# One recurrence step in another order: scores first, forward products and turned sums in two halves of four batches

**Profile.** One profiled execution on the slowest core, in us unless ns is written; L12 is line 12 of the kernel. 1 busy time (PEld: TensorE's weight loads), 2 busy tenths in 40 slices (PEclk: granted clock), 3 DMA queues, 4 the chain that ended last, 5 costly groups with the idle time before them and its releaser, 6 DMA issues. The chain is left out here.

```text
span 1812.7 us, 89093 instructions; the slowest of 8 cores (1798.3 to 1812.7 us)
## 1 busy us (share of the span) xinstructions
PE 1585.7 (87%) x38787; PEld 1038.6 (57%) x38787; DVE 666.4 (37%) x2411; ACT 488.0 (27%) x2122; POOL 488.4 (27%) x958
## 2 busy tenths in 40 slices
PE   5788646399999899999999999999999999999898
PEld 2555315156666666666666666666666666666632
DVE  6545466423233232332333323333232332332243
ACT  3234324122222222222222222222222222222154
POOL 0000221452423323324243232433333414231010
PEclk9789755599999999999999999999999999999989
DMA  1000001300000000000000000000000000000100
GB/s 31 1 1 2 5 2 45 62 9 8 9 9 8 9 8 10 8 9 8 10 8 10 7 10 8 9 10 8 10 8 10 8 9 8 8 8 8 27 1 12
DMA packets 50905, 19.77 MB, mean 11 GB/s; under 512 B 36742, under 2 KB 49110, under 8 KB 50518
## 3 DMA queue, kind: packets, MB, share of 16 engines
q1 hardware_dynamic: 49062, 13.51, 3.7%
q10 hardware_dynamic: 1456, 0.56, 0.2%
HBM read 7.98 MB, written 1.48 MB: 5 GB/s over the span
## 5 line engine op out<-in xcount | busy, mean ns | idle before, releaser
L1983 PE MATMUL rec_bank<-rec_state,rec_h_diag 128*4 128x128 f32 x7968 | 315.5, 273 | 20.1 <-issue 4.2
L2026 PE MATMUL rec_bank<-rec_state_turned,rec_y_diag 128*4 128x128 f32 x7936 | 278.6, 273 | 5.9 <-DVE rec_y_diag L1882 4.4
L1948 PE MATMUL rec_bank<-rec_c_own,rec_d_row 128*32 128x32 f32 (+8 forms) x4984 | 227.9, 270 | 20.6 <-DVE rec_d_row L1894 19.1
L1652 POOL COPY rec_h_cols<-rec_h_diag 128x16 f32<-128x16 f32 x248 | 52.3, 211 | 651.0 <-PE rec_bank L1993 651.0
L1983 PEld LDWEIGHTS rec_bank<-rec_state,rec_h_diag 128*4 128x4 f32 x7968 | 183.8, 85 | 71.3 <-ACT rec_h_diag L1781 58.3
L2026 PEld LDWEIGHTS rec_bank<-rec_state_turned,rec_y_diag 128*4 128x4 f32 x7936 | 167.7, 86 | 53.3 <-DVE rec_y_diag L1882 48.8
L1770 ACT ACTIVATE rec_h_row<-rec_bank 16x128 f32<-16x128 f32 x248 | 66.0, 266 | 440.9 <-PE rec_bank L2000 382.2
L1606 POOL TENSOR_TENSOR rec_c_own<-rec_c_raw,rec_sel_row 128x512 f32<-128x512 f32 (+3 forms) x240 | 173.8, 732 | 0.0
L1948 PEld LDWEIGHTS rec_bank<-rec_c_own,rec_d_row 128*32 128x32 f32 x4984 | 104.4, 108 | 82.2 <-DVE rec_d_row L1894 36.4
L1770 ACT ACTIVATE rec_y_row<-rec_bank 8x64 f32<-8x64 f32 x248 | 52.8, 213 | 354.4 <-PE rec_bank L2043 354.4
L1865 DVE SCALAR_TENSOR_TENSOR rec_om<-rec_h_diag,rec_tg 128x16 f32<-128x16 f32 x248 | 44.8, 181 | 224.6 <-ACT rec_tg L1783 224.6
(11 more groups left out here) (388 smaller groups left out, 2584.4 us busy)
## 6 DMA issues: line engine op xcount, KB each, us to landing
rec_d_rows<-rec_d_row SPq DMA_DIRECT2D x992, 2.0 KB
rec_y_rows<-rec_y_row SPq DMA_DIRECT2D x248, 2.0 KB
rec_h_rows<-rec_h_row SPq DMA_DIRECT2D x248, 8.0 KB
tab_gates_all<-between_gates_by_batch SPq DMA_DIRECT2D x8, 248.0 KB
tok_xin<-in_x_dram SPq DMA_DIRECT2D x2, 512.0 KB, 6.7
rec_ab_col<-between_ab SPq DMA_DIRECT2D x2, 512.0 KB
moe_wr<-in_L_ffn_W_dram SPq DMA_DIRECT2D x2, 512.0 KB
rec_c_raw<-between_c_windows SPq DMA_DIRECT2D x60, 8.0 KB
```

Source lines behind the costliest of these rows:

```text
L1948: mm = e.matmul(bank[q][grp(j), 32 * (k + lo):32 * (k + hi)], drow[:, t % 2, 32 * j:32 * j + 32], Cm[q][:, SLOTS[k] + lo:SLOTS[k] + hi, :] ...
L1983: mm = e.matmul(psP[low(g, 4), :], hdiag[:, own:own + 4], SM[now][:, hf, 2 * g + u, :], start=(g > 0 and hf == 0 and u == 0), stop=(hf == ...
L2026: e.matmul(psB[low(2 * hf + v, 4), :], ydiag[:, v, 4 * u:4 * u + 4], SMT[now][:, 2 * u + v, hf, :], start=(u == 0), stop=False)
```

**Old kernel.**

- time, median of 3 runs (us): 1810.96 (1804.82 to 1813.11)
- profiled execution, span of the slowest core (us): 1812.7
- spans of the 8 cores (us): 1798.3 to 1812.7
- TensorE matmul busy: 1585.7 us, 87%
- VectorE, ScalarE, GpSimd busy: 37%, 27%, 27%
- mean granted TensorE clock, core 1: 0.936

**Computes.**

```python
def _mlp(params, z):
    W0, W1, P0, P1 = params
    h = silu(z @ W0 + z @ P0)
    return h @ W1 + h @ P1

loss_fn = lambda params, kk, vv: jnp.mean((_mlp(params, kk) - vv) ** 2)

def step(carry, xs):
    cp, cm = carry
    k_t, v_t, q_t, a_t, th_t, e_t = xs
    g = jax.vmap(jax.grad(loss_fn))(cp, k_t, v_t)
    nm = m * e_t - th_t * g            # for every parameter
    np_ = p * (1.0 - a_t) + nm
    out_t = jax.vmap(_mlp, in_axes=(0, 0))(np_, q_t)
    return (np_, nm), out_t
```

**Patch.** The scores come before the forward products. The forward products and the turned sum are made for batches 0 to 3 and 4 to 7 apart, in banks of their own, in calls of 32 columns; v enters the turned sum. The y_now tile and its ScalarE copy go, and y_diag holds y a second time. The older part of the gradient is added in one piece after y's transpose. The four additions of the state's renewal follow the last VectorE operation of the step, and two of its turns use bank 7. Not shown: the tables that are laid out for this and the semaphore counts.

```diff
 # VectorE
-                    e.wait_ge(forward, t + 1)
-                    e.tensor_tensor(prow[:, :, :], psP.rearrange("p (m d) -> p m d", m=2), ab_row[:, :, t].unsqueeze(2).to_broadcast([128, 2, D]), ALU.mult).then_inc(rowed, 1)
+                    for o in range(2):
+                        e.wait_ge(forward, 2 * t + o + 1)
+                        e.tensor_tensor(prow[o][:, :, :], psP[o].rearrange("p (m d) -> p m d", m=2), ab_row[:, o, :, t].unsqueeze(2).to_broadcast([128, 2, D]),
+                                        ALU.mult).then_inc(rowed, 1)
...
-                    e.wait_ge(y_ready, t + 1)
-                    e.tensor_tensor(ap(ydiag, 0, [YSTEP, 4], [20, 2]), psY.rearrange("p (j u s) -> p j u s", j=4, u=2)[:, :, :, 0],
-                                    ab_col[:, :, t].rearrange("p (j u) -> p j u", u=2), ALU.mult).then_inc(y_spread, 1)
+                    for o in range(2):
+                        e.wait_ge(y_ready, 2 * t + o + 1)
+                        e.tensor_tensor(ap(ydiag, 2 * YSIDE * (t % 2) + YSTEP * (4 * o + 1) - 1, [YSTEP, 4], [YSIDE, 2]),
+                                        psY[o].rearrange("p (b s) -> p b s", s=2)[:, :, 0].unsqueeze(2).to_broadcast([128, 4, 2]),
+                                        ap(ab_col, 4 * TP * o + t, [TP, 4], [TP - 1 - t, 2]), ALU.mult).then_inc(y_spread, 1)
...
-                    if j == 1:
-                        add_terms(n, 3)
+                    if j in (1, 2):
+                        add_terms(n, 2 * j - 2)
+                        add_terms(n, 2 * j - 1)
 # TensorE
+                    def add_predictions(o):
+                        if o == 0:
+                            e.wait_ge(weighed, t + 1)
+                            landed(e, y_in, Y_DMA, t)
+                        else:
+                            e.wait_ge(rowed, 2 * t + 2)
+                        for g in QUAD:
+                            e.matmul(psY[o][grp(g), :], vrow[c % 2][:, D * i:D * i + D][:, part(g)], sel_v[:, B * o:B * o + B], start=True, stop=False)
+                        for g in QUAD:
+                            e.matmul(psY[o][grp(g), :], Yrow[:, part(g)], scm[:, B * o:B * o + B], start=False, stop=False)
+                        if o == 0:
+                            e.wait_ge(rowed, 2 * t + 1)
+                        for v in range(2):
+                            for g in QUAD:
+                                mm = e.matmul(psY[o][grp(g), :], prow[o][:, v, part(g)], sel_st[:, :], start=False, stop=(v == 1))
+                        mm.then_inc(y_ready, 1)
...
+                    for f in range(2):
+                        for g in QUAD:
+                            mm = e.matmul(psSc[grp(g), :], Hcol[:, f, 2 * g:2 * g + 2, :].rearrange("p b k -> p (b k)"),
+                                          ap(hdiag, HSTEP * f, [2 * HSTEP, B], [1, 2]), start=(f == 0), stop=(f == 1))
+                    mm.then_inc(scored, 1)
...
+                    for o in range(2):
+                        for hf in range(2):
+                            for g in QUAD:
+                                own = HSTEP * (2 * (4 * o + g) + hf)
+                                mm = e.matmul(psP[o][low(g, 2), :], hdiag[:, own:own + 2], SM[now][:, hf, 4 * o + g, :], start=(hf == 0), stop=(hf == 1))
+                        mm.then_inc(forward, 1)
...
-                    e.matmul(psP[low(0, 12), :], v_at[:, :], vrow[c % 2][:, D * i:D * i + 2 * D], start=True, stop=False)
...
+                    add_predictions(0)
                     if t < L:
...
-                        e.transpose(psH, ap(hdiag, 0, [HSTEP, 2 * B]), ident[:, :]).then_inc(h_turned, 1)
+                        e.transpose(psH, hdiag[:, :].rearrange("p (n s) -> p n s", s=2)[:, :, 0], ident[:, :]).then_inc(h_turned, 1)
                         e.wait_ge(sloped, t + 1)
                         e.transpose(psSp, hsp[:, :], ident[:, :]).then_inc(turned, 1)
-                    for o in halves:
-                        e.matmul(psY[o, :], Yrow[:, :], scm[:, :], start=True, stop=False)
-                    e.wait_ge(rowed, t + 1)
-                    for v in range(2):
-                        for o in halves:
-                            mm = e.matmul(psY[o, :], prow[:, v, :], sel_st[:, :], start=False, stop=(v == 1))
-                    mm.then_inc(y_ready, 1)
-                    if last > 1:
-                        add_gradient(t - 1, 1, min(last, LATER))
+                    add_predictions(1)
...
                     for u in QUAD:
+                        if u % 2 == 0:
+                            e.wait_ge(y_spread, 2 * t + u // 2 + 1)
...
-                    if last > LATER:
-                        add_gradient(t - 1, LATER, last)
+                    if last > 1:
+                        add_gradient(t - 1, 1, last)
```

More of the change, by code:

```diff
@@ L1472, in recurrent_layer @@
     QUAD = range(4)
-    HSTEP = 6
-    YSTEP = 5
-    LATER = 7
+    HSTEP = 2
+    YSTEP, YSIDE = 4, 36
     AHEAD = 7
@@ L1509, in recurrent_layer @@
         scm, scb = sb("sc", [128, 2 * B]), sb("sc_back", [128, B])
-        prow, ydiag, yrow, drow = sb("pred_rows", [128, 2, D]), sb("y_diag", [128, 2, 20]), sb("y_row", [B, 2, D]), sb("d_row", [128, 2, 128])
+        prow, ydiag, yrow, drow = [sb(f"pred_rows{w}", [128, 2, D]) for w in range(2)], sb("y_diag", [128, 2, 2 * YSIDE]), sb("y_row", [B, 2, D]), sb("d_row", [128, 2, 128])
         O = sb("outputs", [D, B, L])
         bank = S.banks()
-        psP, psB = bank[2][:, 0:128], bank[2][:, 128:256]
-        psY, psSc, psScb = bank[6][:, 0:16], bank[6][:, 16:32], bank[6][:, 32:40]
+        psP, psB = [bank[2 + w][:, 0:128] for w in range(2)], bank[2][:, 128:256]
+        psY, psSc, psScb = (bank[6][:, 0:B], bank[3][:, 128:128 + B]), bank[6][:, 16:32], bank[6][:, 32:40]
         psH, psYr, psSp = bank[7][0:2 * B, 0:HALF], bank[7][0:B, 128:256], bank[7][:, 256:384]
-        spare = bank[3:6]
-        TERMS = ((0, 0, 0, 0), (1, 0, 1, 0), (2, 0, 2, 0), (0, 1, 0, 1), (1, 1, 1, 1), (3, 0, 2, 1), (2, 1, 0, 0), (3, 1, 1, 0))
-        TURNS = ((0, 0, 2), (0, 1, 0), (1, 0, 1), (1, 1, 2))
+        spare = bank[4:6]
+        TURNS = ((0, 0, 7), (0, 1, 4), (1, 0, 5), (1, 1, 7))
         sem = S.sem
@@ L1528, in recurrent_layer @@
         turned, slope_in, h_turned, h_out = sem("slope_turned"), sem("slope_rows_copied"), sem("h_turned"), sem("h_row_copied")
-        y_ready, y_spread, y_set, y_kept, read_out = (sem(n) for n in ("y_ready", "y_spread", "y_set", "y_kept", "read_out"))
+        y_ready, y_spread, y_kept, read_out = (sem(n) for n in ("y_ready", "y_spread", "y_kept", "read_out"))
         scored_back, weighed_back, y_turned, y_out = sem("scored_back"), sem("back_weighed"), sem("y_turned"), sem("y_row_copied")
@@ L1565, in recurrent_layer, with y_now @@
         by_key = ap(hdiag, 0, [HSTEP, 2], [2 * HSTEP, B])
+        def y_now(t):
+            return ap(ydiag, 2 * YSIDE * (t % 2) + YSIDE + YSTEP - 1, [YSTEP, B])
         with nc.Block() as block:
@@ L1577, in _ @@
                 then(e.memset(ident[:, :], 0.0))
-                for t in (own_batch, sel_st, sel_row, sel_v, v_at):
+                for t in (own_batch, sel_st, sel_row, sel_v):
                     then(e.memset(t[:, :], 1.0))
@@ L1588, in _ @@
                 keep(own_batch[:, :], ALU.is_ge, CH - 1, -1, [[CH, B]])
[L1589 to L1593, removed]
+                keep(sel_st[:, :].rearrange("p (g s) -> p g s", s=2), ALU.is_equal, 0, 1, [[-32, 4], [-1, 2]])
+                keep(sel_v[:, :].rearrange("p (b s) -> p b s", s=2), ALU.is_equal, 0, 1, [[-1, B], [-128, 2]])
                 then(e.tensor_tensor(even_odd[:, :], own_batch[:, 0:2], own_batch[:, 2:4], ALU.add))
@@ L1673, in _ @@
                     e.wait_ge(scored_back, t + 1)
-                    e.wait_ge(y_set, t + 1)
-                    e.tensor_copy(ap(Ycol, k, [CH, B]), ap(ycur, B * (t % 2), [1, B])).then_inc(y_kept, 1)
+                    e.wait_ge(y_spread, 2 * t + 2)
+                    e.tensor_copy(ap(Ycol, k, [CH, B]), y_now(t)).then_inc(y_kept, 1)
             def load_raw(e, c):
@@ L1711, in _ @@
                         load_raw(e, c + 1)
-                        e.wait_ge(y_ready, t)
+                        e.wait_ge(y_ready, 2 * t)
                         load_v(e, c + 1)
@@ L1751, in turned_copy @@
             def turned_copy(e, op, n, r):
-                bh, hf, place_ = TURNS[r]
+                bh, hf, at = TURNS[r]
                 e.wait_ge(turn, 4 * n + r + 1)
-                ps = bank[6] if n == 0 and r == 3 else spare[place_]
+                ps = bank[at if n else (1, 4, 5, 6)[r]]
                 op(SMT[n % 2][:, 4 * bh:4 * bh + 4, hf, :], ps.rearrange("p (b f) -> p b f", b=4)).then_inc(new_turned[r == 3], 1)
@@ L1772, in _, with read @@
                     turned_copy(e, copy, 0, r)
+                def read(t, o):
+                    if t < L:
+                        e.wait_ge(y_spread, 2 * t + o + 1)
+                    else:
```

(103 more changed lines are left out.)

29 lines of the change are left out of this document (13 added, 16 removed).

**Effect.** The edit cost 12.6% of the run time.

| | before | after |
|---|---|---|
| time, median (us) | 1810.76 | 2040.46 (2031.77 to 2044.68, 4 runs) |
| ratio to before, 95% interval | | 1.126 (1.123 to 1.130) |
| profiled execution, slowest core (us) | 1812.7 | 2042.9 |
| first to last forward product in it (us) | 1322.6 | 1560.6 |
| TensorE instructions a step, weight loads and matmuls counted apart | 300 | 392 |

The change makes the kernel slower by 12.6%, about 230 us. In the profiled executions the recurrence alone grew by 238 us. The instructions a step are what the trace records on TensorE (weight loads, matmuls, semaphore instructions) between the first and the last forward product, divided by 248 steps.

What follows compares the result with a forecast made beforehand. TensorE's order of issue between gate activation and backward scores was taken as the bound. 0.29 us x 248 = 72 us, less perhaps 15, plus 17 for renewals: net 74 us slower, 1885 us, range 1825 to 1950.

Steps and rivals of the forecast that it cites:

- the supply of TensorE's instructions: Turned sum on TensorE: 64 instructions instead of 12, priced by issue alone, 0.80 us instead of 0.49; no term for supply.
- the stretch from the forward products to the backward scores: TensorE's order of issue in each recurrence step: about 2.6 us becomes 2.77, or 3.0 and more; 0.2 us longer taken.
- a term of 50 us in the sum: The 0.2 us a step taken for the longer stretch up to the backward scores, over 248 steps.
- The way to the other side: 32-column calls run concurrently well under 12.5 ns, halves hide both vector turnarounds: saves 0.1 us a step, 1786 us; faster 0.10.
- Renewals: Four state additions after a step's last vector operation; make-terms and turns wait about 1 us in each of 17, 17 us.
- Gradient: Older gradient moves to the gap before the next y turnaround, overflowing in steps with many slots, about 0.09 us on average.
- The v product: Taken from its old place ahead of the gate, off the path; steps where TensorE was behind lose it, perhaps 15 us less.

**Why the prediction was wrong.**

The forecast was slower, 1885 us in a range of 1825 to 1950 us; it became 2040.46 us. The direction was right, the size was not, and most of the terms behind it were not what the time went to.

- **Step that failed first: the supply of TensorE's instructions was put at nothing; it is the main cause.** The change raises them from 300 to 392 a step, and TensorE then stands still at the boundaries of blocks of 256 instructions, until the packet with the next block has come. In the recurrence, from the first to the last forward product, 237.1 us of gaps lie there after and 22.1 us before, 215 of the 238 us by which it grew in the profiled runs. With nothing of the change, and only 26 unread small matmul calls a step put into the kernel before (404 instructions a step), the kernel took 2009.4 us instead of 1811.5, with 169.5 us of gaps at the same place; with 13 such calls 1881.5 us and 56.1 us. With the v product alone left out of the changed kernel, 8 calls a step, it took 1925.2 us, and the gaps fell to 150.2 us. The prediction did count 64 pairs of weight load and matmul instead of 12 for the turned sum, but priced them by issue time alone. Two signs were in the trace of before: instruction packets of 16 KB, 308 of them, and pauses of up to 2.4 us marked "issue" in the densest run of small matmuls (9.1 us at line 1940).
- **Step that failed second: the stretch from the forward products to the backward scores, forecast 0.15 to 0.45 us longer, taken as 0.2.** In the steps that meet no boundary and no renewal it did not become longer: from the gate activation on, the lower quartile fell from 2.86 to 2.74 us, and the median stayed (2.86 and 2.88 us). In one such step the prediction's terms measure so. Forward products and scores took 0.92 us, forecast 0.88. The first half of the turned sum took 0.51 us; the forecast was 0.20 + 0.19 + 0.20 for its calls and its wait for the row copy, and 0.2 for a pause behind it that went away. The transposes took 0.32 us, forecast 0.33. The second half's 32 pairs of weight load and matmul were issued in 0.24 us, 8 ns each and not 12.5, forecast 0.40. From there to the backward scores it took 0.50 us, forecast 0.37: the first sixteen backward products hide most of the turnaround, not all. The sum is 2.49 us instead of 2.77, and 2.61 in the kernel before. So a term of 50 us in the sum was at best a saving of 0.12 us x 248 = 30 us (an estimate from the quartiles). The way to the other side that the prediction named, calls well under 12.5 ns and hidden turnarounds, is in part what the path did; the missing term, 215 us, was seven times as large.
- **Renewals: the mechanism was right.** Forecast were 17 us for state additions moved behind the step's last vector operation; TensorE waited 11.8 + 10.7 = 22.5 us for them, where before the view has no wait for the state.
- **Gradient: right in kind, the size too small.** Forecast was 0.09 us a step. From the gradient's rows to the next activation, in steps without a boundary gap there, the lower quartile stayed at 0.68 us, the median rose from 0.68 to 0.89 us and the mean from 0.75 to 0.90 us, since it is the steps with many slots that overflow. No run put this part back alone, so its cost in the total is not isolated.
- **The v product: right that its old place was free; wrong that it stays cheap.** Its old form was one call ahead of the gate; its new form is 8 calls. Leaving them out gave back 115 us. In the profiled runs that is 116 us of the recurrence, and 87 us of them are boundary gaps.
- **Why two forms of the changed kernel do not return to 1811 us.** With the turned sum in 64-column calls the boundary gaps fell to 20.0 us, yet it took 1959.7 us, and without the v product too 1900.7 us. These calls take longer to issue and have a pause of 0.22 us ahead of them: 3.19 us in the stretch that 32-column calls do in 2.74. The 32-column form has the faster path and the worse supply.

Beside the 215 us of gaps, the recurrence grew by 23 us. The shorter path (-30 us), the renewals (22.5 us) and the gradient (0.15 us x 248 = 37 us) come to about 30 us together, an estimate. A longer wait for the y transfer (13.7 us instead of 2.9) and the lower of the two levels of TensorE's granted clock, 71 us instead of 16, also fall into it. These parts overlap and were not separated. That the 32-column change would cost or gain nothing without the gaps is not shown: no run took the gaps away and kept its path.

**What to carry to other kernels.**

Where TensorE runs on many small matmuls, count its instructions per microsecond beside their issue times. Here 256 instructions took about 3.9 us when the supply bound. So a step of 392 instructions cannot be much under 6 us (estimate: 392 / 256 x 3.9) however well it is ordered, while 300 fit into the 5.3 us that a step took on average before. Pauses marked "issue" in the middle of equal instructions, 256 apart, are the sign of it, and splitting an operation into more tiles that run side by side is then no longer free. Near that bound it pays to take instructions out anywhere, even off the path: unread calls put mostly into waits cost 70 us for 13 and 198 us for 26 a step. The count is a warning and no forecast: 404 instructions a step had 169.5 us of gaps in one order, 392 had 237.1 us in another.

**What the runs showed of the hardware.**

- In these kernels TensorE's straight stretch of instructions was supplied in blocks of 256, one packet of 16 KB each. Bound by it, kernels took a median of 3.86 to 3.97 us a block; the gaps were up to 2.6 us. Two parts make up that time. The next packet starts a median 1.3 us after TensorE has passed a boundary, and the instructions in it start no sooner than 2.14 us after the packet's start, a median 2.5 us where TensorE waits for them. The packet itself takes 1.13 us on average. By these figures the limit is the round trip of a packet, more than its bytes. What fills the rest of the trip was not tried.
- 32-column calls with 8 moving columns were issued at 8 ns a pair of weight load and matmul (32 pairs from 1163.13 to 1163.38), where nothing was left to wait for; in the first half, beside the row copy it needs, the same 32 pairs took 0.51 us (1162.30 to 1162.81). They followed the 4-group forward products without a pause. 64-column calls after the same products paused 0.22 us first, and eight pairs of them took 0.34 us (1136.39 to 1136.73), 43 ns each. Why, was not tried.
- A pause of 2.5 us was followed by a lower clock. The stretches of the kernel after (us, PE, PEld, DVE, ACT, POOL busy, PEclk, DMA share, GB/s):

```profile
1144.00:1149.00 5.00, 3.53 (x185) 2.39 (x178) 1.19 (x6) 0.86 (x5) 0.20 (x1) 1.00 0.04 7
1149.00:1153.00 4.00, 1.37 (x128) 1.25 (x128) 0.00 (x0) 0.00 (x0) 0.00 (x0) 0.88 0.04 9
1153.00:1154.50 1.50, 1.23 (x74) 1.09 (x73) 0.00 (x0) 0.20 (x2) 0.00 (x0) 0.50 0.04 11
1154.50:1158.50 4.00, 3.95 (x122) 3.01 (x126) 1.38 (x7) 0.56 (x5) 0.21 (x1) 0.50 0.05 10
```

  From 1152.06 us, in the idle stretch, to 1158.88 us the granted clock is 0.50, the lower level of 1.2 GHz. Over the recurrence it is at that level for 71 us after and 16 us before, a mean of 0.98 and 0.99. Were TensorE at half its rate in all of the 55 us more, that would cost 27 us (an estimate), a small part of the 238.
